# Gated cross-attention layer on one core: bank dealing, magnitude product and minima reordered in the attention stage

## What was changed

Three things change. The banks are dealt in the order in which units begin (a Q unit begins up to a slot ahead of its place in the list), and the unit waited for is the one three places ahead in that same order. The M product is placed between the two K halves where it shared a slot with them, and after the first two of a Q part's inner steps where a Q unit follows it. VectorE takes the minima of both groups one after the other in the even slot. What is computed is the same.

```diff
         for s, job in job_slot.items():
-            slot_units[s + 1] = [(job, "M", 0)] + slot_units.get(s + 1, [])
+            units = slot_units.get(s + 1, [])
+            lead = [u for u in units[:1] if u[1] == "K"]
+            slot_units[s + 1] = lead + [(job, "M", 0)] + units[len(lead):]
...
+        begun = []
+        for s in sorted(slot_units):
+            begun += [u for u in slot_units[s] if u not in begun]
+            begun += [u for (at, u), ks in part_of_q.items() if at == s and u not in begun]
+        BANK = {u: n % 3 for n, u in enumerate(begun)}
+        LAST_IN = dict(zip(begun[3:], begun))
...
             for s in range(NGROUP):
                 if s:
                     invert_sums(s - 1)
-                dve.wait_ge(scores_done, s + 1)
-                nc.vector.tensor_reduce(least[:, s % 2, :],
-                                        bank[3 + s % 2][0:S, 0:HALF].rearrange("p (b k) -> p b k", b=HB),
-                                        AX.X, ALU.min).then_inc(min_done, 1)
+                for g in (s, s + 1) if s % 2 == 0 else ():
+                    dve.wait_ge(scores_done, g + 1)
+                    nc.vector.tensor_reduce(least[:, g % 2, :],
+                                            bank[3 + g % 2][0:S, 0:HALF].rearrange("p (b k) -> p b k", b=HB),
+                                            AX.X, ALU.min).then_inc(min_done, 1)
...
             def project(c, kind, half, ks=range(KC)):
-                u = NUMBER[c, kind, half]
-                if u >= 3 and 0 in ks:
-                    unit_copied(pe, unit_order[u - 3])
+                out = bank[BANK[c, kind, half]]
+                if (c, kind, half) in LAST_IN and 0 in ks:
+                    unit_copied(pe, LAST_IN[c, kind, half])
...
+                held = []
                 for unit in slot_units.get(s, []):
-                    project(*unit, part_of_q.get((s, unit), range(KC)))
+                    ks = part_of_q.get((s, unit), range(KC))
+                    if unit[1] == "M" and unit is not slot_units[s][-1] \
+                            and slot_units[s][slot_units[s].index(unit) + 1][1] == "Q":
+                        held.append(unit)
+                    elif held:
+                        project(*unit, ks[:2])
+                        project(*held.pop())
+                        project(*unit, ks[2:])
+                    else:
+                        project(*unit, ks)
```

More of the change, by code:

```diff
@@ L610, in copy_unit @@
                     act.wait_ge(scores_done, 4 * (c - 1))
-                src = bank[NUMBER[c, kind, half] % 3][:, 0:HALF]
+                src = bank[BANK[c, kind, half]][:, 0:HALF]
                 t = slice(half * HALF, (half + 1) * HALF)
@@ L814, in find_peak @@
                 projected(dve, unit)
-                src = bank[NUMBER[unit] % 3][:, 0:count * P].rearrange("p (r m) -> p r m", r=count)
+                src = bank[BANK[unit]][:, 0:count * P].rearrange("p (r m) -> p r m", r=count)
                 nc.vector.tensor_reduce(wg[:, first:first + count], src, AX.X, ALU.max).then_inc(peak_found, 1)
@@ L893, in copy_v @@
             def copy_v(c, half):
-                u = NUMBER[c, "V", half]
                 projected(dve, (c, "V", half))
@@ L898, in copy_v @@
                 nc.vector.tensor_copy(v_rows[:, c % 2, half * HB:(half + 1) * HB, :],
-                                      bank[u % 3][0:S, :].rearrange("p (b f) -> p b f", b=HB)).then_inc(v_out, 1)
+                                      bank[BANK[c, "V", half]][0:S, :].rearrange("p (b f) -> p b f", b=HB))\
+                    .then_inc(v_out, 1)
             def clip_tile(t):
@@ L924, in finish_scale @@
                     dve.wait_ge(tot_done, 1)
-                src = bank[NUMBER[SUM_W1] % 3 if w == 0 else 5]
+                src = bank[BANK[SUM_W1] if w == 0 else 5]
                 link(nc.vector.tensor_scalar(wtot[:, w, 1:2], src[:, 0:1], 1.0 / (F * H), Q_EPS,
@@ L1209, in project @@
                     if c == NJOB:
-                        last = nc.tensor.matmul(bank[u % 3][:, 0:2 * P], ones[:], region_d[:, 0:2 * P],
+                        last = nc.tensor.matmul(out[:, 0:2 * P], ones[:], region_d[:, 0:2 * P],
                                                 start=True, stop=True)
                     else:
-                        last = nc.tensor.matmul(bank[u % 3][:, 0:P], ones_b, peaks_b, start=True, stop=True)
+                        last = nc.tensor.matmul(out[:, 0:P], ones_b, peaks_b, start=True, stop=True)
                 elif kind == "K":
                     for k in range(LC):
-                        last = nc.tensor.matmul(bank[u % 3][:, 0:HALF], w[:, k, :], ctx_sb[:, k, t],
+                        last = nc.tensor.matmul(out[:, 0:HALF], w[:, k, :], ctx_sb[:, k, t],
                                                 start=(k == 0), stop=(k == LC - 1))
@@ L1221, in project @@
                         for k in range(LC):
-                            last = nc.tensor.matmul(bank[u % 3][0:S, b * P:(b + 1) * P],
+                            last = nc.tensor.matmul(out[0:S, b * P:(b + 1) * P],
                                                     ctx_sb[:, k, n * S:(n + 1) * S], w[:, LC + k, :],
@@ L1228, in project @@
                         pe.wait_ge(xn_lo, KC * (half + 1))
-                    last = split_product(bank[u % 3][:, 0:HALF], wq_p[:, c % 2], xn_T[:, :, :, t], ks, 0, KC - 1)
+                    last = split_product(out[:, 0:HALF], wq_p[:, c % 2], xn_T[:, :, :, t], ks, 0, KC - 1)
                 if KC - 1 in ks:
@@ L1279, in total @@
                 pe.wait_ge(sums_done, w + 1)
-                out = bank[NUMBER[SUM_W1] % 3 if w == 0 else 5]
+                out = bank[BANK[SUM_W1] if w == 0 else 5]
                 return nc.tensor.matmul(out[:, 0:1], ones[:], wtot[:, w, 0:1], start=True, stop=True)
```

## The computation

```python
# attention (16 heads of 64)
xn = layernorm(x)
q = xn @ Wq.T                       # 800 x 1024 . 1024 x 1024
k, v = split(ctx @ Wkv_expand.T)    # context has 256 features
p = softmax(causal(q_h @ k_h.T / 8))
x = x + tanh(g_xattn) * ((p @ v_h) @ Wout.T)
# feed-forward, w1: 4096 x 1024, w2: 1024 x 4096
wq  = clip(round(w * s), -1, 1) / s,   s = 1 / max(mean|w|, 1e-5)
h   = gelu(bitlinear(layernorm(x), w1))       # activations rounded to 8 bits
x = x + tanh(g_ffn) * bitlinear(h, w2)
```

## Where the time went without the edit

| quantity | value |
|---|---|
| median of 3 runs | 483.68 us (482.19 to 486.25) |
| profiled execution | 483.16 us |
| its span | 481.4 us |
| mean granted TensorE clock | 0.982 |
| TensorE busy | 434.9 us (90%) |
| VectorE busy | 291.2 us (60%) |
| ScalarE busy | 260.9 us (54%) |
| GpSimd busy | 155.6 us (32%) |

### Profiler output for the unedited kernel

The page is one execution under the profiler, slowest core; times in us unless marked ns, Lnnn a source line. Parts: engine busy times, 40 slices in busy tenths (PEclk is TensorE's granted clock), DMA queues, the critical chain, the costliest instruction groups (busy, mean ns, idle before and its releaser), DMA issues.

```text
span 481.4 us, 8020 instructions
## 1 busy us (share of the span) xinstructions
PE 434.9 (90%) x2934; PEld 266.1 (55%) x2934; DVE 291.2 (60%) x600; ACT 260.9 (54%) x584; POOL 155.6 (32%) x145
## 2 busy tenths in 40 slices
PE   0686998999887979899999999999998999999996
PEld 0374575756565747476656665455443456655553
DVE  2577685767869898873322842879896584122111
ACT  3464767676766767776457883677775541000000
POOL 1202012111157777871000002487558670000000
PEclk9978999999999999999999999999998999999999
DMA  7960386887328858579749733449987974100011
GB/s 231 296 251 1 120 284 236 305 289 304 126 83 329 300 206 313 179 256 344 279 157 339 248 132 132 123 149 254 224 219 207 252 141 86 71 35 34 37 54 37
DMA packets 51752, 92.19 MB, mean 192 GB/s; under 512 B 29664, under 2 KB 31712, under 8 KB 51584
## 3 DMA queue, kind: packets, MB, share of 16 engines
q1 hardware_dynamic: 51712, 91.67, 59.5%
HBM read 81.82 MB, written 3.28 MB: 177 GB/s over the span
## 4 chain that ended last, share of the span: by engine, by line
PE 59%; DVE 19%; ACT 6%; issue 5%; DMA 4%; POOL 4%; SPq 1%; ACTq 0%; POOLq 0%; DVEq 0%
PE pair L1190 22%; PE pair L1394 18%; PE pair L1222 6%; PE pair L1357 4%; DMA region_c<-ctx_t 3%; PE bank L1272 2%; DVE wm L808 2%; DVE h_part L1069 2%; DVE region_w L904 2%; POOL region_i L519 2%; ACT region_aw L734 2%; POOL region_i L539 2%; ACT region_q L665 2%; DMA region_aw<-region_c 2%; DVE region_w L836 1%
## 5 line engine op out<-in xcount | busy, mean ns | idle before, releaser
L1357 PE MATMUL pair<-region_w,region_q 128*128 128x512 fp8e4 (+1 forms) x448 | 89.8, 384 | 1.3 <-ACT region_aw L734 1.3
L519 POOL TENSOR_SCALAR region_i<-stage,wtot 128x1024 int16<-128x1024 f32 x64 | 74.5, 1175 | 47.0 <-DVE region_w L904 26.3
L1190 PE MATMUL pair<-region_x,region_w 128*128 128x400 f16 x384 | 71.7, 342 | 7.0 <-ACT region_h L614 5.1
L555 POOL TENSOR_TENSOR region_q<-region_q,srcp 100x400 f32<-100x400 f32 x32 | 38.0, 1188 | 112.7 <-DVE srcp L966 112.7
L1190 PE MATMUL pair<-region_aw 128*128 128x400 f16 x384 | 66.8, 333 | 0.0
L1357 PEld LDWEIGHTS pair<-region_w,region_q 128*128 128x128 bf16 (+1 forms) x448 | 39.3, 99 | 48.5 <-issue 2.7
L1190 PEld LDWEIGHTS pair<-region_x,region_w 128*128 128x128 f16 x384 | 37.0, 100 | 37.8 <-ACT region_h L614 8.7
L1190 PEld LDWEIGHTS pair<-region_aw 128*128 128x128 f16 x384 | 37.2, 98 | 26.3
L633 ACT ACTIVATE region_i<-stage 128x1024 bf16<-128x1024 f32 x45 | 47.7, 1060 | 5.4 <-DMA stage<-w 3.8
L1158 DVE TENSOR_TENSOR region_q<-pair,region_q 128x384 f32<-128x384 f32 (+1 forms) x16 | 9.2, 574 | 60.3 <-PE pair L1394 58.2
L1394 PE MATMUL pair<-region_aw,region_w 128*128 128x416 bf16 x256 | 45.2, 339 | 0.0
(11 more groups left out here) (159 smaller groups left out, 651.2 us busy)
## 6 DMA issues: line engine op xcount, KB each, us to landing
stage<-w SPq DMA_DIRECT2D x120, 512.0 KB, 4.7
region_w<-wq SPq DMA_DIRECT2D x8, 512.0 KB, 4.7
region_w<-wout SPq DMA_DIRECT2D x8, 512.0 KB, 4.7
region_w<-x_tok SPq DMA_DIRECT2D x8, 400.0 KB
region_x<-x_t SPq DMA_DIRECT2D x4, 800.0 KB, 7.2
region_w<-wkv SPq DMA_DIRECT2D x8, 256.0 KB, 4.3
out_t<-region_q SPq DMA_DIRECT2D x8, 208.0 KB, 1.9
out_t<-region_q SPq DMA_DIRECT2D x8, 192.0 KB, 1.9
```

What stands on the lines that cost most here:

```text
L519: nc.gpsimd.tensor_scalar(wint[:, int_slot(t), :], stage_tile(n), wtot[:, p // 2, 2:3], 0.0, ALU.mult, ALU.add).then_inc(w_int, 1)
L555: nc.gpsimd.tensor_tensor(sm[:, g % NSM], sm[:, g % NSM], srcp[:, g % 2, :].to_broadcast([S, HB, S]), ALU.mult).then_inc(normed, 1)
L1190: last = nc.tensor.matmul(out, wk[a], xk[b], start=(k == first and n == 0), stop=(k == final and n == 2))
L1357: last = nc.tensor.matmul(out[g * REST:g * REST + w, :], x, w1_q[:, j:j + 4, kk, :], start=(kk == 0), stop=(kk == KC - 1))
```

## Expected

Between 60 and 215 us TensorE and VectorE were taken to share the limit. Of 14.8 us of removable waits, 3.3 + 2.2 + 0.5 = 6 us was to be gained, giving 478.0 us, range 473.0 to 483.5.

## Timing with the edit

The kernel now needs 0.92% less time.

| | before | after |
|---|---|---|
| median | 483.68 us (7 runs, 481.86 to 486.25) | 478.98 us (7 runs, 477.75 to 482.28) |
| ratio | 1 | 0.9908, 95% interval 0.9879 to 0.9937 |
| span of the profiled execution | 481.4 us | 476.0 us |
| mean granted TensorE clock | 0.982 | 0.986 |

The kernel is faster by 4.7 us, 0.9%. The larger part comes from the minima, and they pay mainly at a place that neither the diff nor the prediction speaks of: a one-column VectorE operation that was held while GpSimd worked. The experiments show this for the kernel before; first the rows that answer to those of before.

A forecast was written before the change was run, and what follows sets the result against it.

The forecast's parts named there:

- its three terms: Savings forecast between 60 and 215 us: 3.3 us where VectorE is full, 2.2 us early, 0.5 us for the minima.
- the minima: Scores wait 4.8 us for exponentials; the odd group's minimum no longer stands behind even-slot VectorE work: 0.5 us gained.
- the early waits: Early in the 60 to 215 us stretch, where TensorE is busy 20.9 of 22.5 us: 2.2 us gained.
- the moved product: Where VectorE is full, the step product to Q to V to VectorE's copy shortens 1.1 us in three rounds: 3.3 us.
- about half the time: Q's first-part wait for K's copy, 5.1 us over five, goes where no product stands between K halves: 2.5 us removable.

## Review

### Why the prediction was right in its time and wrong in its parts

It said 478.0 us (473.0 to 483.5), and 478.98 us was measured. Direction and size hold; its sum of 6 us was 1.3 us too large, and it leaned to a gain of over 1% (0.54) where 0.9% came. That the time fits is in part luck: of its three terms the minima were set too low and the early waits too high, and the gain of the moved product was cancelled by a cost that it did not name.

**The main cause** is a collision between VectorE and GpSimd that the paired minima avoid. In the kernel before, a product of one column (a weight tile's scale times the gate, two VectorE tensor operands) took 2.23 us in three of its five instances between 136 and 200 us, the time of the two GpSimd rounding tiles beside it. The minima alone made the kernel 3.3 us faster (479.4 against 482.7 us, ratio 0.9936), about two thirds of the whole. Writing that one product as a tensor by per-partition scalar operation, with the minima left alone, made it 4.3 us faster (479.4 against 483.7 us), and pairing the minima on top of that brought nothing (479.7 us). The Trainium skill, "GPSIMD Engine Reference", section 8 (Key points), says that GpSimd shares its SBUF interfaces with VectorE and contends with VectorE instructions that have two SBUF inputs. The traces agree: 2.23 us with two such inputs beside GpSimd's work, 0.21 us with one.

The collision is not all that the minima changed. Of the 2.9 us by which the steps between score starts shrank in the trace with the minima alone, 1.8 us lie where the product was held and 1.1 us in the last stretch of attention, where the scores had waited 1.70 us for exponentials behind the odd minimum and the granted clock had then been at half. That minimum stood behind VectorE work that GpSimd held, so the two parts are not cleanly apart. The kernel with the product in its other form kept two waits of this kind (1.52 and 1.45 us), since there the next operation was held instead (3.10 us for 1.27 us), and pairing the minima on it won 0.9 us in that stretch and lost 1.9 us ahead of it. Not tested is the other form of the product on the changed kernel itself; its traces show that between 136 and 200 us one instance of the product took 0.88 us and no other more than 0.31 us, and that with the minima put back three took 2.23 us again.

**The minima: mis-sized.** The prediction gave them 0.5 us, for an exponential no longer held behind VectorE's work. Alone they are worth 3.3 us, and 2.5 us are lost when they are put back. The mechanism that it named is real, but it is the smaller part (about 1.1 of 2.9 us in the trace, with the clock drop in it); the larger part, the one-column product, was in the trace of before and is not in the prediction.

**The magnitude product: the waits went, the time did not.** The product waits for a diagonal matrix that VectorE makes. The prediction took it that the matmuls put ahead of the product cover each of these waits, and they did: 7.5 us became none. It then gave three rounds of four slots 1.1 us each. With the places of the product put back alone the kernel took 478.7 us, the same. Inside the Q part the placement is worth 2.6 us (478.7 to 476.1 us), not far from the 3.3 us forecast. Between the K halves it costs 2.9 us (476.1 against 479.0 us), and this the prediction missed. There Q's start waits for ScalarE's copy of the first K half, which stands behind VectorE's minimum and the exponentials; a wait taken away ahead of it is added to it (1.10 + 1.38 us became 2.53 us). The banks dealt by beginning make this worse: with the product ahead of K it is the product that stands three places ahead of Q, with the product between the K halves it is the first K half. In slot 12 that wait is 1.94 us, where the kernel with the product ahead of K waits 0.33 + 0.41 us.

**The banks: sized at twice what came, and given back later.** The prediction had Q's wait for the copy of K go "about half the time" and took half of the 5.1 us for it, 2.2 us gained early. But the five waits of before are 0.50, 0.26, 1.56, 1.38 and 1.38 us, and the two that could go, where no product shares a slot with K, are the first two, 0.76 us together. They went, and the two steps that hold them became 1.1 us shorter. The other three stand where the product was moved between the K halves: there the waits grew to 1.94, 2.53 and 2.53 us, a fourth of 2.54 us was new, and the sum rose to 9.5 us. With the dealing alone changed the kernel took 482.6 us against 482.7; in its trace the 1.1 us came back as a longer wait of the scores for the exponentials and as clock drops.

**What the prediction left out: the clock.** Taking waits away in a row of engines that depend on each other merged two short waits into one long one, and in several traces the granted clock then fell to half, 1.2 GHz: in the changed kernel once, after a wait of 2.53 us, at a price of 1.4 us (14.62 us at half clock against 13.18 us at full clock for the same TensorE work behind the same wait). The Trainium skill, "TensorE: Matmul & The Clock Gate", Part 1, says that the throttled state is the default and activity releases it; the trace agrees, with 0.50 granted right behind the wait and 1.00 again from 170 us on. The kernel before also had a drop, behind a wait of 1.70 us, and its stretch took 1.4 us more than the same one at full clock (9.67 against 8.24 us), so on balance the clock adds little to the difference.

The parts add up: 0.31% for placing and dealing together (the kernel with the minima put back) and 0.64% for the minima alone make 0.95%, where 0.92% was measured for all. Not settled is how much of the 2.9 us at K, and of the 3.3 us of the minima, is the clock drop in the average execution; only one execution of each kernel was traced.

### What to carry to other kernels

A wait that is removed pays only if the engine does not wait for the next link of the same chain right after it; follow the chain past the wait before giving it a price, and compare the sum of both waits. Where buffers rotate, moving a unit changes who stands in front of whom: list the unit that each one waits for after the move. And look for tiny operations with a long duration, by their longest instance: if its time equals that of another engine's work beside it, it may be held by it. Another form of the operation tests this and may be worth as much as a reordering; look then whether the next operation is held in its place.

### What the runs showed of the hardware

- A VectorE product of two one-column tensors took 2.23 us where it started together with two GpSimd tiles (2.21 us in all), 1.13 us where it started together with one (1.11 us), 0.31 us where it met only the end of one, and 0.16 us away from them; with a per-partition scalar as the second operand it took 0.21 us in all eight instances, beside GpSimd too. The stall can move on: the next operation of this kind, 128x1024 with two tensor operands, then took 2.01 or 3.10 us instead of 1.27 us.
- Two VectorE clips of 16-bit tiles took 1.29 us, and 2.32 us when a GpSimd tile started right behind their start. GpSimd was held in turn: its normalisation of 100x400 took 2.29 us where the clips came into its run and 0.85 us where they started after it, in slot 16. A VectorE reduction of 128x1024 took 1.21 us beside GpSimd and away from it.
- The granted clock fell to 0.50 behind single TensorE waits of 1.70, 2.28, 2.53 and 2.67 us, but not behind every one of them: in the changed kernel three waits are of about 2.53 us and one is followed by a drop. The traces in which no wait from 140 to 220 us was longer than 1.6 us show no drop there: minima alone, product places put back, products at K put back, and both with the other form of the gate product.
